# Step codes made piece by piece beside a recurrence, and a reordered copy of the context for the last products of layer 4

## The chip, the cores and the metric

The kernel runs on one core of one Trainium2 chip. A core has five engines that run their own instruction streams and meet at semaphores: PE (matmuls), DVE (vector operations), ACT (functions, and one of the two queues that issue DMAs here), POOL and SP (the other DMA queue). The metric is the device time of one execution in microseconds (us); less is better.

## The reference, cut to what matters

Four batches of 256 rows of 128 numbers go through four layers of attention and four feed-forward parts, each added to x behind a gate. The change touches the third part (alignment of the context with x by dynamic time warping) and the fifth (attention between the 16 heads of one row).

```python
def _dtw_cost(D):                       # R[i,j] = D[i,j] + min(up, left, diagonal)
    ...
        def col_step(left, inp):
            d_ij, up, diag = inp
            r = d_ij + jnp.minimum(jnp.minimum(up, left), diag)
    ...
def _backtrack(R, T1, T2):              # from the last cell to the first
    ...
        choice = jnp.argmin(jnp.stack([cd, cu, cl]))    # diagonal, up, left
    ...
expanded = jnp.zeros((T_large, d)).at[j_idx].add(small[i_idx] * valid)
...
def _L2_xattn_ref(q, k, v):             # q: layernorm(x); k and v: the context
    ...
    qh = q.reshape(B, S, NHEADS, hd)    # 16 heads of 8 numbers, within one row
    scores = jnp.einsum('bsqd,bskd->bsqk', qh, kh) / math.sqrt(hd)   # causal mask over heads
    attn = jax.nn.softmax(scores, axis=-1)
    out = jnp.einsum('bsqk,bskd->bsqd', attn, vh)
```

## The kernel before

All engines' streams are written out by hand; an engine runs its instructions in the order in which they are written, and waits are semaphore counts.

**Layer 1's recurrence.** The table R of each batch is computed from both ends to its middle, so there are eight half tables of 128 rows. Each takes 16 partitions ("lanes"), a lane holding 16 of the 256 columns, and each lane runs two rows behind its left neighbour. That makes 128 + 30 = 158 steps (`SLOTS`) for all lanes at once. One step on DVE is three instructions: the minimum of up and diagonal into `mbh` (L1394), the border column handed to the next lane (L1396), and a scan along the 16 columns into `Rh` (L1402).

**Codes.** After the last step, three DVE instructions over all 158 x 16 cells make a code per cell in `Cw` (L1405 to L1408): 2 for left, 1 for up, 0 for diagonal. SP writes `Cw` to a scratch array `dC` in DRAM (L390) and reads it back into `Cl` with the lanes' lags taken out (L395). PE turns `Cl` in 16 transposes (L712), ACT and DVE copy the two halves out of PSUM into `CT` (L952, L1443), and eight DMAs, four on SP's queue and four on ACT's, bring it into `Cs` (L401, L1072): strips of eight rows on the partitions, 256 columns along the free axis.

Between the codes and the transposes, DVE takes the last rows (`lastr`, sent by four small DMAs) and finds by nine small instructions where the two halves meet (L1423 to L1439).

**Backtracking on DVE.** From `Cs` come a mask `msk` and a penalty `pen` in plain tensor_scalar passes (L1450, L1453) and a first operand `xn` (L1451). For each of the eight rows of a strip a scan (L1456, L1465) carries positions through runs of left steps; between two scans stand two instructions, the penalty added (L1460) and the minimum (L1462). Then a scan over all rows (L1475), a chain over strips (L1482) and over rows (L1492) follow, one instruction after the other. After that PE multiplies with the context (L747) and the experts of layer 1 begin.

**Experts.** For each batch PE runs eight experts in pairs of stages (L782 up, L794 down), ACT applies the relu, and DVE adds up (L1661). Between the additions DVE does layer 4's attention between heads for the batch before: `head_scores` (products L1552, sums L1556), the softmax, `head_values` (products L1590, sums L1595). The last batch's attention between heads stands after the experts, mixed with the next layers' work. L1552 reads the context `cx` as it lies; L1590 reads it with the head index innermost, that is in steps of eight numbers:

```python
kv = cx[:, b * T + t, 0:kk * HD].rearrange("p (k d) -> p d k", d=HD)
own.settle(1)
own(v.tensor_tensor(prs[t], sc2[:, t, 4 * qb:4 * qb + 4, 0:kk].unsqueeze(2)
                    .broadcast_to([P, 4, HD, kk]), kv.unsqueeze(1).broadcast_to([P, 4, HD, kk]), ALU.mult))
```

## Time and profile before

| | us |
|---|---|
| median of 3 runs (lowest, highest) | 567.06 (566.37, 568.18) |
| the profiled execution | 565.48 |
| its span, first to last instruction | 563.7 |
| busy in the span: PE / DVE / ACT / POOL | 342.0 / 397.6 / 149.4 / 45.6 |
| mean granted clock of PE, as a share of full speed | 0.747 |

The span is about 1.8 us shorter than the execution. A busy share says little here: the stages have different limits. From 188 to 277 us hardly anything but DVE and DMAs works (the recurrence and the codes), from 334 to 460 us PE is nearly always busy (experts), and before and after that the engines take turns.

### The profile page before, as it was taken

Reading aid. Unit: us, or ns where it says so; the run is one execution under the profiler, and the core shown is the slowest. Engines: PE = TensorE matmul, PEld = TensorE weight load, DVE = VectorE, ACT = ScalarE, POOL = GpSimd, SP = SyncE. Lnnn points to the kernel's source line nnn. Section 1 sums busy time; section 2 is a strip of 40 time slices with the busy share of each in tenths; the row PEclk is TensorE's granted clock in tenths of the full one; section 3 lists DMA queues with packets and bytes.
Section 4 is the critical chain, followed back from the end, with each engine's and each line's share of the span. In section 5 each row is a group of like instructions: output and inputs, shape, how many; then the busy total and the mean of one; then the engine's idle time right before and its main releaser. Section 6 shows DMA issues by size and latency. Waiting matters only on the chain.

```text
span 563.7 us, 7098 instructions
## 1 busy us (share of the span) xinstructions
PE 342.0 (61%) x2385; PEld 264.9 (47%) x2385; DVE 397.6 (71%) x1546; ACT 149.4 (27%) x293; POOL 45.6 (8%) x67
## 2 busy tenths in 40 slices
PE   2764878797885200000230169999999984488596
PEld 2543546464474100000220159989898962155474
DVE  2687827778226499999469764678999799968620
ACT  2251263441514200000020035355554511022021
POOL 2046000000000000000000002500000000010100
PEclk9956859576797555555585569999999997559895
DMA  5150000000090420000220000000000000000000
GB/s 126 38 157 0 1 1 2 0 2 1 6 292 2 160 55 1 1 1 0 85 38 5 0 0 2 1 2 0 2 1 1 1 2 0 1 0 1 10 10 19
DMA packets 14405, 14.47 MB, mean 26 GB/s; under 512 B 2522, under 2 KB 11040, under 8 KB 14112
## 3 DMA queue, kind: packets, MB, share of 16 engines
q1 hardware_dynamic: 13656, 13.74, 8.3%
q10 hardware_dynamic: 712, 0.27, 0.3%
q8 instruction: 19, 0.31, 0.2%
q14 instruction: 18, 0.15, 0.1%
HBM read 10.60 MB, written 2.81 MB: 24 GB/s over the span
## 4 chain that ended last, share of the span: by engine, by line
PE 45%; DVE 28%; issue 19%; ACT 4%; DMA 2%; POOL 1%; ACTq 0%; SPq 0%; DVEq 0%; POOLq 0%
PE PS L782 10%; PE PS L794 9%; DVE Z L1248 4%; ACT big L1020 3%; PE PS L844 2%; PE PS L555 2%; DVE y L1197 2%; PE PS L876 2%; PE PS L887 2%; PE PS L621 2%; DVE acc L1684 2%; PE PS L484 2%; DVE weff L1352 1%; DVE junk L1482 1%; DVE x L1203 1%
## 5 line engine op out<-in xcount | busy, mean ns | idle before, releaser
L1132 ACT ACTIVATE Z<-PS,b1c 128x256 f32<-128x256 f32 x128 | 53.6, 470 | 50.8 <-PE PS L782 49.9
L782 PE MATMUL PS<-yT,big 128*128 128x256 f32 x256 | 62.2, 387 | 1.9 <-ACT yT L952 1.9
L794 PE MATMUL PS<-big,Z 128*128 128x128 f32 x512 | 62.6, 276 | 0.0
L794 PEld LDWEIGHTS PS<-big,Z 128*128 128x128 f32 x512 | 61.2, 192 | 1.6
L712 PE MATMUL PS<-identb,Dun 128*128 128x128 bf16 x16 | 1.9, 313 | 91.6 <-issue 91.6
L782 PEld LDWEIGHTS PS<-yT,big 128*128 128x128 f32 x256 | 47.1, 194 | 8.3 <-ACT yT L952 3.0
L712 PEld LDWEIGHTS PS<-identb,Dun 128*128 128x128 bf16 x16 | 1.7, 166 | 91.9 <-issue 91.9
L1203 DVE SCALAR_TENSOR_TENSOR x<-PS,gate,x 128x256 f32<-128x256 f32 x20 | 9.6, 481 | 45.7 <-PE PS L587 23.7
L1248 DVE TENSOR_REDUCE Z<-PS 128x4 f32<-128x1024 f32 x32 | 37.9, 1218 | 5.1 <-PE PS L521 4.8
L952 ACT ACTIVATE Z<-PS 128x512 fp32r<-128x512 f32 (+3 forms) x36 | 18.5, 525 | 72.1 <-PE PS L528 39.7
L431 POOL TENSOR_TENSOR rstd<-veps,halfc 128x2 f32<-128x2 f32 x16 | 11.2, 699 | 323.3 <-DVE veps L1189 323.3
L1402 DVE TENSOR_TENSOR_SCAN Z<-Z,Dw 128x17 f32<-128x17 f32 x158 | 30.7, 194 | 8.9 <-DMA Dw<-dD 8.8
L1394 DVE TENSOR_TENSOR Z<-Z 128x16 f32<-128x16 f32 x158 | 27.8, 176 | 5.4
L1197 DVE TENSOR_SCALAR y<-x,mv,rstd 128x128 f32<-128x128 f32 x64 | 23.4, 475 | 11.4 <-POOL rstd L431 10.6
L1020 ACT ACTIVATE big<-PS 128x2048 f32<-128x2048 f32 x16 | 28.7, 1884 | 1.5 <-PE PS L545 1.5
L1661 DVE SCALAR_TENSOR_TENSOR acc<-PS,wts,acc 128x128 f32<-128x128 f32 x64 | 19.3, 342 | 11.8 <-PE PS L794 11.8
L952 ACT ACTIVATE yT<-PS 128x256 f32<-128x256 f32 x24 | 9.1, 392 | 68.8 <-PE PS L484 68.7
L844 PE MATMUL PS<-yzd,yT 128*128 128x512 f32 x32 | 21.6, 804 | 9.4 <-DVEq L1690 9.4
L952 ACT ACTIVATE Dun<-PS 128x1024 bf16<-128x1024 bf16 x1 | 1.0, 1023 | 91.5 <-PE PS L712 91.5
L521 PE MATMUL PS<-qk 32*128 32x256 f32 x128 | 18.9, 402 | 9.8 <-DVE Z L1248 7.7
L474 POOL TENSOR_TENSOR rstd<-veps,halfc 128x2 f32<-128x2 f32 (+1 forms) x13 | 10.0, 771 | 178.6 <-DVE veps L1189 178.6
L484 PE MATMUL PS<-ident,y 128*128 128x128 f32 x56 | 13.9, 351 | 16.6 <-DVE y L1197 14.4
(284 smaller groups left out, 754.8 us busy)
## 6 DMA issues: line engine op xcount, KB each, us to landing
big<-in_L_ffn_W SPq DMA_DIRECT2D x1, 2048.0 KB
dD<-Dun SPq DMA_DIRECT2D x1, 1071.0 KB, 6.8
Dw<-dD SPq DMA_DIRECT2D x1, 1071.0 KB
...
```

Of the source, the lines that this page charges most:

```text
L484: mm = pe.transpose(PS[:, lnbank(L, b), t * P:(t + 1) * P], y[:, b * T + t, :], ident[:])
L782: mm = pe.matmul(PS[:, 2 + 2 * (n % 2) + c // 2, (c % 2) * S:(c % 2 + 1) * S], w1[:, e, c * P:(c + 1) * P], yT[:, b, :], start=True, stop= ...
L794: mm = pe.matmul(PS[:, 6 + n % 2, t * D:(t + 1) * D], hT[:, CH * (n % 2) + c, t * P:(t + 1) * P], w2[:, e, c, :], start=(c == 0), stop=(c ...
L844: pe.matmul(PS[:, EXP[n % 3], :], yT[:, b, t * P:(t + 1) * P], WeT[:, 4 * h:4 * h + 4, :].rearrange("p e d -> p (e d)"), start=True, stop=True
L952: return act.activation(out_, in_, ACT.Copy)
L1020: act.activation(pT[:, t, 2 * NI * jp:2 * NI * (jp + 1), :].rearrange("p (j i) q -> p i j q", j=2), PS[:, at_:at_ + 4, :].rearrange("p i ( ...
L1132: last = act.activation(hT[:, CH * (n % 2) + c, :], PS[:, 2 + 2 * (n % 2) + c // 2, (c % 2) * S:(c % 2 + 1) * S], ACT.Relu, bias=b1c[:, e ...
L1197: ins = v.tensor_scalar(y[:, n, :], x[:, n, :], mv[:, n, 0:1], rstd[:, n:n + 1], ALU.subtract, ALU.mult)
L1248: v.tensor_reduce(mneg[:, jp, t, :].rearrange("p (i c) -> p i c", i=NI)[:, 2 * half:2 * half + 2, 4 * jp:4 * jp + 4:2], PS[:, at_:at_ + 2, ...
L1394: dp(v.tensor_tensor(mbh[:, st, 1:W1C], prev[:, 0:W], prev[:, 1:W1C], ALU.min))
L1402: dp(v.tensor_tensor_scan(Rh[:, st + 1, :], mbh[:, st, :], Dw[:, st, :], BIG, ALU.min, ALU.add))
L1661: ins = v.scalar_tensor_tensor(out=ab[:, t, :], in0=PS[:, 6 + n % 2, t * D:(t + 1) * D], scalar=wts[:, b % 2, t, e:e + 1], in1=ab[:, t, :] ...
```

## The change

- **Codes in pieces.** The 158 steps are cut in 12 pieces: seven of 16, one of 10, three of 8 and a last one of 12. For each of the first 11 PE forms the two differences (least minus diagonal, left minus least) in PSUM by products with the identity and its negative, ACT makes 0/1 of them (Relu with scale -1, then Sign), PE adds them with weights 1 and -2, and ACT copies the result into `Cw`. The last piece is made on DVE as before, on 192 instead of 2528 columns. `minus` and `twob`, the two new weights, are made on DVE in layer 0.
- **No way through DRAM.** As soon as the pieces that a lane needs are in `Cw`, its 128 rows go straight into `Cl`: 16 DMAs of 8 partitions x 4 KB, eight on SP's queue and eight on ACT's. Lanes 10 to 15 need the last piece.
- **Codes as operands.** The new codes are 1 (up), -2 or -1 (left), 0 (diagonal). The copies into `CT` multiply them by `FAR` = 2^14, so that `Cs` itself is the scans' first operand, and `msk` and `pen` go; positions are shifted below zero to fit. The penalty add (L1460) becomes a scalar_tensor_tensor. DVE's copy into `CT` now stands ahead of the nine small instructions.
- **A copy of the context** with the head index innermost, `cxd`, made by ACT once; `head_values` reads it.

```diff
+PIECES = list(range(0, H - 15, 16)) + [H - 6, H + 2, H + 10, H + 18, SLOTS]
+PAIRS = list(zip(PIECES, PIECES[1:]))
+LANES_OF = [[l for l in range(LANES) if lo < G * l + H <= hi] for lo, hi in PAIRS]
...
-            sp.wait_ge(s["codes"], 1)
-            sp.dma_start(dC, Cw[:].rearrange("p s c -> p (s c)")).then_inc(s["codes_w"], 16)
+            for n, lanes in enumerate(LANES_OF):
+                if n + 1 < len(PAIRS):
+                    sp.wait_ge(s["codes"], n + 1)
+                else:
+                    sp.wait_ge(s["codes_e"], 1)
+                for l in lanes[0::2]:
+                    sp.dma_start(Cl[l::LANES].rearrange("p r c -> p (r c)"),
+                                 Cw[l::LANES, G * l:G * l + H, :].rearrange("p r c -> p (r c)")).then_inc(s["cl_r"], 16)
             sp.wait_ge(s["last_s"], 1)
             sp.dma_start(ends_f[0:B], lastr[0:P // 2]).then_inc(s["last_r"], 16)
             sp.dma_start(ends_b[0:B, 1:S + 1], lastr[P // 2:P]).then_inc(s["last_r"], 16)
-            sp.wait_ge(s["codes_w"], 16)
-            sp.dma_start(Cl.rearrange("p r c -> p (r c)"),
-                         bass.AP(tensor=dC.tensor, offset=0,
-                                 ap=[[LANES * SLOTS * W, NP], [SLOTS * W + G * W, LANES], [1, H * W]])
-                         ).then_inc(s["cl_r"], 16)
...
+            for n, (lo, hi) in enumerate(PAIRS[:-1]):
+                cols = (hi - lo) * W
+                least, left = mbh[:, lo:hi, 1:W1C], Rh[:, lo + 1:hi + 1, 0:W]
+                pe.wait_ge(s["own_dp"], 3 * hi)
+                if n >= 2:
+                    pe.wait_ge(s["rl_s"], n - 1)
+                pe.matmul(PS[:, n % 2, 0:cols], ident[:], least, start=True, stop=False)
+                pe.matmul(PS[:, n % 2, 0:cols], minus[:], Rh[:, lo:hi, 0:W], start=False, stop=True)
+                pe.matmul(PS[:, n % 2, cols:2 * cols], ident[:], left, start=True, stop=False)
+                pe.matmul(PS[:, n % 2, cols:2 * cols], minus[:], least, start=False, stop=True).then_inc(s["df_p"], 1)
+                pe.wait_ge(s["sg_s"], n + 1)
+                if n >= 2:
+                    pe.wait_ge(s["codes"], n - 1)
+                pe.matmul(PS[:, 2 + n % 2, 0:cols], identb[:], steps[:, n % 2, 0, 0:cols], start=True, stop=False)
+                pe.matmul(PS[:, 2 + n % 2, 0:cols], twob[:], steps[:, n % 2, 1, 0:cols], start=False, stop=True
+                          ).then_inc(s["cd_p"], 1)
+            pe.wait_ge(s["codes"], len(PAIRS) - 1)
+            pe.wait_ge(s["cl_r"], 16 * LANES)
...
+            for n, (lo, hi) in enumerate(PAIRS):
+                cols = (hi - lo) * W
+                if n + 1 < len(PAIRS):
+                    at = steps[:, n % 2, :, 0:cols]
+                    act.wait_ge(s["df_p"], n + 1)
+                    act.activation(at, PS[:, n % 2, 0:2 * cols].rearrange("p (k m) -> p k m", k=2), ACT.Relu, scale=-1.0
+                                   ).then_inc(s["rl_s"], 1)
+                    act.wait_ge(s["rl_s"], n + 1)
+                    act.activation(at, at, ACT.Sign).then_inc(s["sg_s"], 1)
+                    act.wait_ge(s["cd_p"], n + 1)
+                    copy(Cw[:, lo:hi].rearrange("p s c -> p (s c)"), PS[:, 2 + n % 2, 0:cols]).then_inc(s["codes"], 1)
+                    act.wait_ge(s["codes"], n + 1)
+                else:
+                    act.wait_ge(s["codes_e"], 1)
+                for l in LANES_OF[n][1::2]:
+                    act.dma_start(Cl[l::LANES].rearrange("p r c -> p (r c)"),
+                                  Cw[l::LANES, G * l:G * l + H, :].rearrange("p r c -> p (r c)")).then_inc(s["cl_r"], 16)
...
+            act.wait_ge(s["cl_r"], 16 * LANES)
+            copy(cxd[:], cx[:].rearrange("p n (k d) -> p n d k", d=HD)).then_inc(s["cxd_s"], 1)
...
+                    own(v.tensor_scalar(minus[:], ident[:], -1.0, None, ALU.mult))
+                    own(v.tensor_scalar(twob[:], ident[:], -2.0, None, ALU.mult))
+                    own.settle()
...
-            own(v.tensor_tensor(lfc, Rh[:, 1:SLOTS + 1, 0:W], mbh[:, :, 1:W1C], ALU.is_lt))
-            own(v.tensor_tensor(Cw[:], Rh[:, 0:SLOTS, 1:W1C], Rh[:, 0:SLOTS, 0:W], ALU.is_lt))
-            own.settle()
-            v.scalar_tensor_tensor(out=Cw[:], in0=lfc, scalar=2.0, in1=Cw[:], op0=ALU.mult, op1=ALU.max
-                                   ).then_inc(s["codes"], 1)
+            lo, hi = PAIRS[-1]
+            step = steps[:, 2, :, 0:(hi - lo) * W].rearrange("p k (s c) -> p k s c", c=W)
+            own(v.tensor_tensor(step[:, 0], mbh[:, lo:hi, 1:W1C], Rh[:, lo:hi, 0:W], ALU.is_lt))
+            own(v.tensor_tensor(step[:, 1], Rh[:, lo + 1:hi + 1, 0:W], mbh[:, lo:hi, 1:W1C], ALU.is_lt))
+            own.settle()
+            v.scalar_tensor_tensor(out=Cw[:, lo:hi], in0=step[:, 1], scalar=-2.0, in1=step[:, 0],
+                                   op0=ALU.mult, op1=ALU.add).then_inc(s["codes_e"], 1)
...
+            v.wait_ge(s["clT_p"], 2)
+            v.tensor_scalar(CT.rearrange("p n (l c) -> p (n l) c", c=W)[:, :, W // 2:W],
+                            PS[:, 3, :].bitcast(BF16).rearrange("p (c n) -> p n c", c=W // 2), FAR, None, ALU.mult
+                            ).then_inc(s["ct_s"], 1)
...
-            own(v.tensor_scalar(msk, Cs, -FAR, 1.25 * FAR, ALU.mult, ALU.add))
-            own(v.scalar_tensor_tensor(out=xn[:, 0, :], in0=Cs[:, 0, :], scalar=0.0, in1=iot[:, 0:S],
-                                       op0=ALU.is_gt, op1=ALU.add))
-            own(v.tensor_scalar(pen, Cs, 0.5, 2 * FAR, ALU.min, ALU.mult))
-            own(v.memset(Gp[:, :, 0:1], 0.0))
-            own.settle()
-            own(v.tensor_tensor_scan(Gp[:, 0, 1:S + 1], msk[:, 0, :], xn[:, 0, :], 0.0, ALU.max, ALU.min))
+            own(v.scalar_tensor_tensor(out=xn[:, 0, :], in0=Cs[:, 0, :], scalar=0.0, in1=iom[:, 0:S],
+                                       op0=ALU.not_equal, op1=ALU.add))
+            own(v.memset(Gp[:, :, 0:1], -float(S)))
+            own.settle()
+            own(v.tensor_tensor_scan(Gp[:, 0, 1:S + 1], Cs[:, 0, :], xn[:, 0, :], 0.0, ALU.max, ALU.min))
             own.settle()
             for r in range(1, R):
                 g0, g1 = (r - 1) % 2, r % 2
-                own(v.tensor_tensor(Gx[:], Gp[:, g0, 0:S], pen[:, r, :], ALU.add))
+                own(v.scalar_tensor_tensor(out=Gx[:], in0=Cs[:, r, :], scalar=0.0, in1=Gp[:, g0, 0:S],
+                                           op0=ALU.max, op1=ALU.add))
                 own.settle()
                 own(v.tensor_tensor(Gx[:], Gx[:], Gp[:, g0, 1:S + 1], ALU.min))
                 own.settle()
                 to = Gb[:] if r == R - 1 else Gp[:, g1, 1:S + 1]
-                ins = v.tensor_tensor_scan(to, msk[:, r, :], Gx[:], 0.0, ALU.max, ALU.min)
+                ins = v.tensor_tensor_scan(to, Cs[:, r, :], Gx[:], 0.0, ALU.max, ALU.min)
...
-                    kv = cx[:, b * T + t, 0:kk * HD].rearrange("p (k d) -> p d k", d=HD)
+                    kv = cxd[:, b * T + t, :, 0:kk]
```

What stands on DVE at the end of the recurrence, before (`Z` holds `Rh` and `mbh`, `Y` the last rows):

```order
L1394 TENSOR_TENSOR Z<-Z 128x16
L1402 SCALAR_TENSOR_TENSOR Z<-Z,Dw 128x17
L1405 TENSOR_TENSOR Z<-Z 128x2528
L1406 TENSOR_TENSOR Cw<-Z 128x2528
L1408 SCALAR_TENSOR_TENSOR Cw<-Z,Cw 128x2528
L1411 TENSOR_TENSOR Y<-Z,lastsel 128x256
L1414 TENSOR_REDUCE lastr<-Y 128x16
```

and now, at the same place:

```order
L1444 TENSOR_TENSOR Z<-Z 128x16
L1452 SCALAR_TENSOR_TENSOR Z<-Z,Dw 128x17
L1457 TENSOR_TENSOR Z<-Z 128x192
L1458 TENSOR_TENSOR Z<-Z 128x192
L1460 SCALAR_TENSOR_TENSOR Cw<-Z 128x192
L1463 TENSOR_TENSOR Y<-Z,lastsel 128x256
L1466 TENSOR_REDUCE lastr<-Y 128x16
```

The three instructions over 2528 columns are three over 192.

On ACT, before, from the last copies ahead of the recurrence's end to the DMAs into `Cs` (`Dun` holds `Cl`, `CT` and `Cs`):

```order
L952 ACTIVATE yzd<-PS 128x512 x2
L1065 DMA Y<-lastr 4x16x16
L1066 DMA Y<-lastr 4x16x16
L952 ACTIVATE Dun<-PS 128x128x8
L1072 DMA Dun<-Dun 16x8x256 x4
L952 ACTIVATE We<-PS 128x512 x2
```

and now, from the DMAs of the last piece but two (the other pieces' rows stand ahead of these):

```order
L1106 DMA Dun<-Cw 8x2048 x2
L1096 ACTIVATE Z<-PS 128x2x128
L1099 ACTIVATE Z<-Z 128x2x128
L979 ACTIVATE Cw<-PS 128x128
L1106 DMA Dun<-Cw 8x2048 x5
L1109 DMA Y<-lastr 4x16x16
L1110 DMA Y<-lastr 4x16x16
L1112 ACTIVATE Dun<-PS 128x128x8
L1117 DMA Dun<-Dun 16x8x256 x4
L979 ACTIVATE Cw<-cx 128x1024
L979 ACTIVATE We<-PS 128x512 x2
```

The last piece that ACT works on and five of its eight lane DMAs stand ahead of the two small DMAs of the last rows, and the copy of the context ahead of the copies for layer 6. (Two of the five belong to that piece, three to DVE's.)

On DVE, from the meeting point to the second row's operand, before:

```order
L1439 SCALAR_TENSOR_TENSOR ech<-cross,sides 8x1
L1443 COPY Dun<-PS 128x128x8
L1450 TENSOR_SCALAR Z<-Dun 128x2048
L1451 SCALAR_TENSOR_TENSOR Z<-Dun,iot 128x256
L1453 TENSOR_SCALAR Z<-Dun 128x2048
L1454 MEMSET Gp 128x2
L1456 SCALAR_TENSOR_TENSOR Gp<-Z 128x256
L1460 TENSOR_TENSOR Gx<-Gp,Z 128x256
L1462 TENSOR_TENSOR Gx<-Gx,Gp 128x256
```

and now:

```order
L1496 SCALAR_TENSOR_TENSOR ech<-cross,sides 8x1
L1504 SCALAR_TENSOR_TENSOR Z<-Dun,acc 128x256
L1506 MEMSET Gp 128x2
L1508 SCALAR_TENSOR_TENSOR Gp<-Dun,Z 128x256
L1512 SCALAR_TENSOR_TENSOR Gx<-Dun,Gp 128x256
L1515 TENSOR_TENSOR Gx<-Gx,Gp 128x256
```

Two whole-table passes are gone, the copy from PSUM has moved ahead, and one instruction per row has another kind.

## Rows read from the trace of the kernel before

**Rows 1.** The page: engines' shares of the chain that ended last.

```profile
PE 45%; DVE 28%; issue 19%; ACT 4%; DMA 2%; POOL 1%; ACTq 0%; SPq 0%; DVEq 0%; POOLq 0%
```

**Rows 2.** DVE in order of time (start, length, line, operation; idle before it).

```profile
259.73 0.19 DVE L1402 TENSOR_TENSOR_SCAN Z<-Z,Dw 128x17 f32<-128x17 f32 x1
259.95 2.79 DVE L1405 TENSOR_TENSOR Z<-Z 128x2528 bf16<-128x2528 f32 x1
...
265.48 2.79 DVE L1408 SCALAR_TENSOR_TENSOR Cw<-Z,Cw 128x2528 bf16<-128x2528 bf16 x1
...
272.86 0.41 DVE L1423 TENSOR_TENSOR Y<-Y 8x256 f32<-8x256 f32 x1 [2.87 <-DMA Y<-lastr]
...
279.56 1.23 DVE L1443 COPY Dun<-PS 128x1024 bf16<-128x1024 bf16 x1 [3.17 <-PE PS L712]
286.88 1.23 DVE L1450 TENSOR_SCALAR Z<-Dun 128x2048 f32<-128x2048 bf16 x1 [6.09 <-DMA Dun<-Dun]
288.02 0.42 DVE L1451 SCALAR_TENSOR_TENSOR Z<-Dun,iot 128x256 f32<-128x256 bf16 x1
...
289.10 0.70 DVE L1456 TENSOR_TENSOR_SCAN Gp<-Z 128x256 bf16<-128x256 f32 x1
289.83 0.29 DVE L1460 TENSOR_TENSOR Gx<-Gp,Z 128x256 bf16<-128x256 bf16 x1
```

**Rows 3.** DVE's first scan of the recurrence.

```profile
190.71 0.19 DVE L1402 TENSOR_TENSOR_SCAN Z<-Z,Dw 128x17 f32<-128x17 f32 x1 [8.77 <-DMA Dw<-dD]
```

**Rows 4.** SP's queue in the same stretch: the read from DRAM.

```profile
271.24 0.63 SPq L395 DMA_DIRECT2D Dun<-dC  x1
```

**Rows 5.** ACT's queue in the same stretch: DMA issues.

```profile
269.29 1.47 ACTq L1065 DMA_DIRECT2D Y<-lastr  x1
270.79 0.57 ACTq L1066 DMA_DIRECT2D Y<-lastr  x1
...
280.82 2.83 ACTq L1072 DMA_DIRECT2D Dun<-Dun  x4
```

**Rows 6.** PE after the step codes.

```profile
277.63 1.90 PE L712 MATMUL PS<-identb,Dun 128*128 128x128 bf16 x16 [91.57 <-issue]
...
281.13 1.06 PE L726 MATMUL PS<-yzd,cxT 128*128 128x128 f32 x4
```

**Rows 7.** The page: groups by line (busy us, mean ns of one; idle before, releaser).

```profile
L1132 ACT ACTIVATE Z<-PS,b1c 128x256 f32<-128x256 f32 x128 | 53.6, 470 | 50.8 <-PE PS L782 49.9
L782 PE MATMUL PS<-yT,big 128*128 128x256 f32 x256 | 62.2, 387 | 1.9 <-ACT yT L952 1.9
```

**Rows 8.** DVE instructions by line, all shapes of a line together.

```profile
L1661 DVE SCALAR_TENSOR_TENSOR acc<-PS,wts,acc 128x128 f32<-128x128 f32 x64 | 19.3, 342 | 11.8 <-PE PS L794 11.8
...
L1590 DVE TENSOR_TENSOR prod<-yzd,cx 128x128 f32<-128x128 f32 (+3 forms) x16 | 11.6, 725 | 0.1
...
L1352 DVE SCALAR_TENSOR_TENSOR weff<-ads,wB,weff 128x128 f32<-128x128 f32 x7 | 7.8, 1112 | 0.2
...
L1552 DVE TENSOR_TENSOR prod<-y,cx 128x128 f32<-128x128 f32 (+3 forms) x16 | 7.7, 484 | 0.1
```

**Rows 9.** Busy time of each engine, 42 to 52 us (layer 0).

```profile
42.00:52.00 10.00, 2.16 (x26) 0.99 (x19) 9.61 (x14) 0.60 (x2) 9.16 (x11) 0.67 0.00 0
```

**Rows 10.** DVE and PE at the end of the last batch's experts.

```profile
456.60 2.05 PE L794 MATMUL PS<-big,Z 128*128 128x128 f32 x16
...
460.12 0.60 DVE L1661 SCALAR_TENSOR_TENSOR acc<-PS,wts,acc 128x128 f32<-128x128 f32 x2
```

**Rows 11.** PE in the tail.

```profile
494.28 2.07 PE L859 MATMUL PS<-Z,wqp 128*128 128x256 f32 x4 [5.28 <-DVE Z L1700]
```

**Rows 12.** DVE after layer 0's first batch.

```profile
54.62 0.87 DVE L1317 SCALAR_TENSOR_TENSOR qk<-Z,spl,PS 128x256 fp32r<-128x256 f32 x2 [2.27 <-issue]
```

**Rows 13.** Loads of ACT's function tables.

```profile
173.48 1.28 ACT L1045 ACT_TABLE_LOAD   x1
...
385.40 1.28 ACT L1091 ACT_TABLE_LOAD   x1
```

45 lines of the change are left out of this document (23 added, 22 removed).

## The prediction

> **What bounds the kernel now.** I read the page first: the chain that ended last runs 45% on PE and 28% on DVE, and 19% of it is "issue" [rows 1], most of which is one wait of PE, 91.57 us long, that ends at 277.63 [rows 6]. So the chain through DVE and the DMAs before 277.63 is hidden behind the word "issue", and I followed it in the timelines of DVE, SP and ACT. The reader should see there: the last scan of the recurrence ends at 259.92; three instructions over 2528 columns fill DVE to 268.27; the way through DRAM and the transposes ends with a copy at 279.56; DVE then waits 6.09 us for the DMAs into Cs and starts again at 286.88 [rows 2]. From there to the experts DVE works without another long wait. In those 27 us DVE is the bound only up to 268.27; afterwards it is DMA latency, two hops of it. In the experts PE is the bound: its up-matmuls idle 1.9 us in total over 256 [rows 7]. DVE takes over only late in the last batch, and in the tail.
>
> **The codes.** Before, DVE needs 268.27 - 259.95 = 8.3 us after the last scan for 2528 columns, 1.10 ns per column [rows 2]. Three instructions over 192 columns remain. The nearest price is 0.29 to 0.42 us for 256 columns [rows 2]; I take 0.33 each, 1.0 in all. Cw is complete at 260.95, 7.3 us earlier. The other eleven pieces must not be late. The last of them can start when step 146 of 158 ends: from the first scan at 190.71 to the last at 259.73 are 157 steps of 0.44 us [rows 2, 3], so 12 steps before 259.92, at 254.65. Four f32 products of 128 columns took 1.06 us [rows 6]; two ACT passes and a copy at no more than 0.47 [rows 7], two short products at no more than 0.3, and some 0.1 per hand-over make 3.4: 258.05, then two DMA issues per queue, 259.5. That is 1.4 us before the last piece's own DMAs, on each queue. The pieces before it come every 3.5 us and cost ACT 1.4, a wait for PE and one or two issues, 3.2 at most. So the 11 pieces cost nothing on the path; if this cover were gone, the lane DMAs would start late by what is missing, one for one.
>
> **The transfer.** Before, it is 277.63 - 268.27 = 9.36 us from the codes to PE. Now three DMAs on each queue follow the last code. Four issues took 2.83 on ACT and one 0.63 on SP [rows 4, 5], so I put 0.7 for each and 2.1 for three: 263.05. (ACT's first issue after a pause took 1.47 [rows 5]; here two of its own have just gone out, so I leave that as 0.8 of upper range.) From the end of an issue to the use of its data the trace shows three cases: 1.5 us for the small last-row DMAs (last issue ends 271.36, used at 272.86 [rows 2, 5]), 3.2 us for the eight DMAs into Cs (280.82 + 2.83 = 283.65 to 286.88 [rows 2, 5]), and 5.8 us for the read from DRAM (271.87 to 277.63 [rows 4, 6]). None of them is eight partitions of 4 KB from SBUF to SBUF. The lanes' six late DMAs hold 192 KB, those into Cs 512 KB, the small ones 16 KB; I take 2.2, nearest to the small ones, and keep 1.5 and 5.8 for the range. PE starts at 265.25 instead of 277.63: 12.4 us earlier in all, of which 5.1 are the transfer.
>
> A rule that speaks against this part: the Trainium skill, page "DMA: Bandwidth & Descriptors", section "Why a DMA increments its semaphore by 16 and not by 1", says that a DMA spreads over the largest number of engines up to 16 that divides the outer size on both sides, so that eight partitions use eight engines, always the lowest ones. By its figure of about 27 GiB/s per engine the six late DMAs' 24 KB per engine are 0.85 us instead of 0.42, an estimate; the sum would be 0.4 us worse. No row of this trace shows such a DMA.
>
> **What queues behind it.** SP and ACT issue the last rows' four small DMAs behind the lanes' (two each): they end about 264.4 and land near 265.9. DVE does not ask for them before the copy out of PSUM, which stands ahead of them now: PE's transposes take from 277.63 to 279.56, 1.93 us [rows 2, 6], that copy and its hand-over 1.26 (279.56 to 280.82 [rows 2, 5]), so the DMAs into Cs start at 268.45. The nine small instructions (272.86 to 279.56 - 3.17 = 276.39, so 3.5 us [rows 2]) run under the 6.06 us of those DMAs (280.82 to 286.88). They end near 272.0 and Cs is there at 274.5: hidden, with 2.5 us to spare. ACT's copy of the context, 1,024 numbers per partition, comes after its share of the issues, and delays only copies for layer 6, for which this path does not wait. It costs nothing.
>
> **Opening the scans.** From 286.88 to the first scan at 289.10 DVE makes msk, xn and pen, 2.22 us [rows 2]. Only xn remains, 0.42 and a hand-over: 0.48. This saves 1.74. The seven penalty adds go from tensor_tensor in bf16, 0.29, to scalar_tensor_tensor; the one over 256 columns with an immediate scalar took 0.42 [rows 2]. That is 7 x 0.13 = 0.9 back; bounds are 0 and, at 0.47 with hand-over, 1.3. The eight scans read Cs in bf16 now instead of msk in f32. No row here shows such a pair; kind and type together make 0.13 in the adds, so I allow 1.0 either way for the eight and take nothing.
>
> Up to the experts the sum is -12.4 - 1.74 + 0.9 = -13.2 us.
>
> **The copy of the context.** The products of head_values took 725 ns on the mean, those of head_scores, over as many elements and shapes, 484 [rows 8]; they differ in the step at which the context is read. There are 16 of each on prod and as many on the other buffer, eight of them per batch: 8 x 0.241 = 1.93 us per batch. In the batches with PE-bound experts this hides. In the last batch's experts DVE adds up at 460.12, while PE's last products end at 456.60 + 2.05 = 458.65 [rows 10]; so 1.4 of the 1.93 counts, the rest becomes a wait for PE. The tail's batch stands on DVE's path: PE waits 5.28 us for it until 494.28 [rows 11]; all 1.93 counts. Together -3.3, bounds 0 and -3.9.
>
> **Layer 0.** minus and twob, two passes over 128 columns and a wait, about 0.7 us by the 0.29 for 256 columns [rows 2] and the neighbours' hand-overs, fall in a pause of DVE of 2.27 us [rows 12]: nothing. Without that pause they would cost their 0.7.
>
> **Sum.** -13.2 - 3.3 = -16.5. The profiled execution took 565.48, its span 563.7; 547.2 + 1.8 around it is 549.0. That execution is 1.6 us below the median of the runs, 567.06; so I predict 550.6 for the median.
>
> **Rivals.**
> (a) The lane DMAs land late. Eight partitions of 4 KB behave like the DRAM read, 5.8 us instead of 2.2: the path grows by 3.6, and the time is 554.2. For it: that read also moved 4 KB rows and was the slowest of the three. Against it: it read DRAM just written, and moved 2.7 times as much.
> (b) The reordered copy gives nothing, because the products are slow for another reason, or the tail gives it back in a wait for PE: 550.6 + 3.3 = 553.9. Against it: the two lines differ in nothing but that operand's step and the order of the broadcast. For it: PE's products are slow in the tail (0.52 us for 256 columns at 494.28 [rows 11], 0.387 on the mean in the experts [rows 7]), and where engines take turns a part may be lost in a wait.
> (c) Slower: the recurrence itself stretches, because PE and ACT now read and write beside it, where before nothing did. Place: the 158 steps on DVE. It decides from 16.5/158 = 0.104 us per step, 0.44 to 0.54; twice that gives 567 + 16.5 = 583.6. For it: seven DVE instructions in layer 0 took 1,112 ns each, where others of the same kind and shape took 342 [rows 8]. Against it: POOL was busy 9.16 of the 10 us there [rows 9], and the change puts nothing on POOL; PE and ACT worked too, but they work beside DVE in the experts as well, where the 342 were measured.
> (d) ACT reloads its function tables for each piece, since Sign is new beside Relu and Copy. A load is 1.28 us [rows 13]; two per piece make ACT's share 4 us plus issues, over the 3.5 us period, and the last pieces end some 4 us late: 554.6. Against it: after the load for the square root, the experts' Relu [rows 7] and the copies ran from 173.48 to the load at 385.40 without another [rows 13], so cheap functions do not force one. The Trainium skill, page "ScalarE: Activation LUTs", section "Table sets: the hidden batching unit", names relu, copy, identity and abs as members of every set, but not Sign; by that alone the question stays open.
>
> **Chances.** The forecast, 548.5 to 552.7: 0.72. (a) 0.10, (b) 0.06, (c) 0.04, (d) 0.02; the remaining 0.06 lies below 548.5. Range for 8 in 10: from 547.4 (landing in 1.5: -0.7; adds for nothing: -0.9; scans -1.0; all of both batches' products: -0.6) to 554.6 (a, b and d). A measurement of this kernel can tell 0.3%, 1.7 us, from no change. Faster by more than that: all but (c), so 0.95; within it 0.02; slower 0.03.
>
> **What would show it.** In the profile after: the last scan still near 259.9 with 0.44 per step (else c); three DVE instructions over 192 columns ending near 261.0; PE's 16 transposes starting near 265.3 (near 269: a); the first scan near 275.0; the penalty adds at 0.42; the head_values products at the mean of the head_scores products, 484 (else b); four table loads of ACT (else d). The forecast is wrong if the transposes start after 268, or if the stretch from the experts' start to the end does not shorten by 2 to 4 us.

## The result, and the profile after

The changed kernel takes 549.42 us (median of four runs, 546.79 to 556.94) beside 566.71 for the kernel before in the same comparison: a ratio of 0.968, 95% interval 0.963 to 0.972. One of the four, 556.94, counts as a slow run and is not in the ratio. The profiled execution took 548.91, its span 547.1; before, 565.48 and 563.7.

The chain that ended last no longer has 19% of "issue" in it; what had been hidden behind that word is now followed through DVE and the DMAs [rows 1]:

```profile
PE 47%; DVE 37%; DMA 6%; ACT 5%; issue 3%; ACTq 1%; POOL 1%; SPq 0%; DVEq 0%; POOLq 0%
```

DVE from the last scan of the recurrence to the end of the row loop, to be read against [rows 2]. Three instructions of 0.36 us stand where three of 2.79 stood; the copy out of PSUM comes before the small instructions; between the wait for the DMAs (2.75) and the first scan of the way back (276.54) there is one pass and no mask:

```profile
261.45 0.19 DVE L1452 TENSOR_TENSOR_SCAN Z<-Z,Dw 128x17 f32<-128x17 f32 x1
261.68 0.36 DVE L1457 TENSOR_TENSOR Z<-Z 128x192 bf16<-128x192 f32 x1
261.96 0.35 DVE L1458 TENSOR_TENSOR Z<-Z 128x192 bf16<-128x192 f32 x1
262.34 0.36 DVE L1460 SCALAR_TENSOR_TENSOR Cw<-Z 128x192 bf16<-128x192 bf16 x1
...
268.61 1.23 DVE L1475 TENSOR_SCALAR Dun<-PS 128x1024 bf16<-128x1024 bf16 x1 [3.98 <-PE PS L739]
...
276.02 0.42 DVE L1504 SCALAR_TENSOR_TENSOR Z<-Dun,acc 128x256 f32<-128x256 bf16 x1 [2.75 <-DMA Dun<-Dun]
...
276.54 0.69 DVE L1508 TENSOR_TENSOR_SCAN Gp<-Dun,Z 128x256 bf16<-128x256 bf16 x1
277.27 0.42 DVE L1512 SCALAR_TENSOR_TENSOR Gx<-Dun,Gp 128x256 bf16<-128x256 bf16 x1
...
287.75 2.27 DVE L1527 SCALAR_TENSOR_TENSOR Z<-Dun,Dw 128x2048 f32<-128x2048 bf16 x1
```

ACT, PE and the queues in the same stretch, which answer to [rows 4 to 6]: the eleventh piece's copy into `Cw` ends at 260.16, 1.5 us before the last scan does; ACT's last three lane DMAs of L1106 are out at 264.90; the transposes start at 266.60; the DMAs into `Cs` are issued from 269.87; the copy of the context costs ACT 2.04:

```profile
259.88 0.28 ACT L979 ACTIVATE Cw<-PS 128x128 bf16<-128x128 f32 x1 [0.49 <-PE PS L732]
...
260.18 4.72 ACTq L1106 DMA_DIRECT2D Dun<-Cw  x5
...
266.60 1.90 PE L739 MATMUL PS<-identb,Dun 128*128 128x128 bf16 x16 [6.76 <-DMA Dun<-Cw]
...
269.87 2.83 ACTq L1117 DMA_DIRECT2D Dun<-Dun  x4
...
272.74 2.04 ACT L979 ACTIVATE Cw<-cx 128x1024 f32<-128x1024 f32 x1 [4.03 <-issue]
```

DVE's groups by line (busy us, mean ns of one; idle before), for [rows 8]: `head_values` (L1647) now takes what `head_scores` (L1607) takes, 483 instead of 725. The experts' additions (L1718) take what they took (344 and 342), but DVE waits longer for PE ahead of them, 13.1 us in all instead of 11.8:

```profile
L1718 DVE SCALAR_TENSOR_TENSOR acc<-PS,wts,acc 128x128 f32<-128x128 f32 x64 | 19.4, 344 | 13.3 <-PE PS L821 13.1
...
L1607 DVE TENSOR_TENSOR prod<-y,cx 128x128 f32<-128x128 f32 (+3 forms) x16 | 7.7, 484 | 0.1
...
L1647 DVE TENSOR_TENSOR prod<-yzd,Cw 128x128 f32<-128x128 f32 (+3 forms) x16 | 7.7, 483 | 0.1
```

PE at the end of the last batch's experts and in the tail, for [rows 10, 11]: the wait behind the last products is 1.08 instead of 2.50, the wait before the tail's first retention products (`wqp`, L859 and now L886; the expectations call them the tail's up-products) 3.92 instead of 5.28. Before:

```profile
461.15 0.68 PE L834 MATMUL PS<-ber,Dw 8*128 8x128 f32 x4 [2.50 <-DVE lgs L1608]
461.76 4.13 PE L844 MATMUL PS<-yzd,yT 128*128 128x512 f32 x6
```

After:

```profile
445.73 2.05 PE L821 MATMUL PS<-big,Z 128*128 128x128 f32 x16
448.87 0.68 PE L861 MATMUL PS<-ber,Dw 8*128 8x128 f32 x4 [1.08 <-DVE lgs L1665]
...
479.65 2.08 PE L886 MATMUL PS<-Z,wqp 128*128 128x256 f32 x4 [3.92 <-DVE Z L1757]
```

Cut into stretches, each the difference of two starts or ends in the timelines of the profiled executions (the last batch's first addition is the row `acc<-PS,gms,Y` on DVE, L1684 and now L1741; the expectations call it the last fold):

| from ... to | before | after | difference | forecast |
|---|---|---|---|---|
| start ... first scan of the recurrence | 190.71 | 192.33 | +1.62 | 0 |
| ... end of its last scan | 69.21 | 69.31 | +0.10 | 0 |
| ... first transpose of the codes | 17.71 | 4.96 | -12.75 | -12.4 |
| ... first scan of the way back | 11.47 | 9.94 | -1.53 | -1.7 |
| ... first up-product of the experts | 45.22 | 45.72 | +0.50 | +0.9 |
| ... first bias product of the experts | 5.11 | 6.43 | +1.32 | 0 |
| ... first product after the experts | 121.72 | 120.18 | -1.54 | -1.4 |
| ... first retention products | 33.13 | 30.78 | -2.35 | -1.9 |
| ... start of the last batch's first addition (DVE) | 23.72 | 21.77 | -1.95 | 0 |
| ... end of the span | 45.7 | 45.7 | 0 | 0 |

The five stretches that have a term in the forecast give -17.67 where it had -16.5; the others, which had none, give +1.09. Why they move is seen in PE's granted clock. Layer 0's last products, 148 to 156 us, of before and of after (busy time of PE, PEld, DVE, ACT and POOL; then the granted clock, the DMA share and GB/s):

```profile
148.00:156.00 8.00, 6.61 (x74) 3.85 (x66) 2.95 (x15) 1.89 (x5) 0.70 (x1) 0.93 0.16 31
```

```profile
148.00:156.00 8.00, 7.90 (x51) 3.91 (x44) 2.89 (x14) 1.48 (x4) 0.69 (x1) 0.50 0.01 2
```

The execution of the changed kernel reached this place 1.7 us earlier, and then ran it at half speed (0.50, the level of 1.2 GHz), the other at 0.93. In the 8 us ahead of it both had stood at 0.50, PE busy for 6.42 us of them in the changed kernel and for 6.16 in the one before. That lost it the lead and more. From the experts' first up-product to the first bias product the granted clock is 0.59 after and 0.75 before.

### The profile page after: what moved, and what is told of

Read it like the earlier page. It is cut to its first block, busy times and chain, and to the rows that moved or that the text cites. A ratio compares the mean times of both kernels' runs of the same rounds, so it can differ in the third digit from the quotient of the medians.

```text
span 547.1 us, 7398 instructions
## 1 busy us (share of the span) xinstructions
PE 381.8 (70%) x2495; PEld 291.1 (53%) x2495; DVE 382.9 (70%) x1547; ACT 167.1 (31%) x327; POOL 45.6 (8%) x67
## 4 chain that ended last, share of the span: by engine, by line
PE 47%; DVE 37%; DMA 6%; ACT 5%; issue 3%; ACTq 1%; POOL 1%; SPq 0%; DVEq 0%; POOLq 0%
PE PS L809 11%; PE PS L821 11%; DVE Z L1295 4%; DVE Z L1452 4%; DVE Z L1446 3%; ACT big L1047 3%; PE PS L563 3%; DVE Z L1444 3%; PE PS L629 2%; DMA Dw<-dD 2%; DVE acc L1741 2%; PE PS L903 2%; DVE y L1244 2%; PE PS L914 2%; DMA dD<-Dun 2%
## 5 line engine op out<-in xcount | busy, mean ns | idle before, releaser
L809 PE MATMUL PS<-yT,big 128*128 128x256 f32 x256 | 63.4, 392 | 1.9 <-ACT yT L979 1.9
L1718 DVE SCALAR_TENSOR_TENSOR acc<-PS,wts,acc 128x128 f32<-128x128 f32 x64 | 19.4, 344 | 13.3 <-PE PS L821 13.1
L871 PE MATMUL PS<-yzd,yT 128*128 128x512 f32 x32 | 18.9, 713 | 10.6 <-DVEq L1747 10.6
L724 PE MATMUL PS<-Z,ident 128*128 128x256 f32 (+2 forms) x22 | 10.5, 575 | 21.0 <-DVE Z L1452 20.8
L1446 DVE STREAM_SHUFFLE Z<-Z 128x1 f32<-128x1 f32 x157 | 23.8, 151 | 0.0
L563 PE MATMUL PS<-big,Z 128*32 128x256 f32 x256 | 23.7, 534 | 0.0
```

The costliest lines, as they stand in the source:

```text
L563: mm = pe.matmul(PS[32 * i:32 * (i + 1), 4 + jp, jj * S:(jj + 1) * S], vaug[:, kt, h, :], pT[:, kt, h, :], start=(kt == 0), stop=(kt == T ...
L809: mm = pe.matmul(PS[:, 2 + 2 * (n % 2) + c // 2, (c % 2) * S:(c % 2 + 1) * S], w1[:, e, c * P:(c + 1) * P], yT[:, b, :], start=True, stop= ...
L1446: dp(v.stream_shuffle(mbh[:, st + 1, 0:1], prev[:, W:W1C], shift))
L1718: ins = v.scalar_tensor_tensor(out=ab[:, t, :], in0=PS[:, 6 + n % 2, t * D:(t + 1) * D], scalar=wts[:, b % 2, t, e:e + 1], in1=ab[:, t, :] ...
```

## The experiments

**The copy of the context alone**, in the kernel before.

```diff
+            act.wait_ge(s["cl_r"], 16)
+            copy(cxd[:], cx[:].rearrange("p n (k d) -> p n d k", d=HD)).then_inc(s["cxd_s"], 1)
...
-                    kv = cx[:, b * T + t, 0:kk * HD].rearrange("p (k d) -> p d k", d=HD)
+                    kv = cxd[:, b * T + t, :, 0:kk]
```

> The kernel before, with one part of the change alone: ACT makes the head-innermost copy of the context, and head_values reads it. Theory A (the edit is worth what the shorter products save on the path): products at 484 ns instead of 725; the last batch's experts end 1.4 us earlier, the tail's batch 1.9 to 2.4; from the experts' start to the end 3.3 to 3.8 us less, median 563.2 (562.3 to 564.0). Theory B (more comes with it: PE idles less in the tail and its granted clock between the last head products and the next up-products rises from 0.63, as in the changed kernel, where that stretch alone became 2.0 us shorter): 5.5 us less, 561.2. Theory C (the shorter products become waits for PE): within 1 us of 566.7.

Measured: 562.91 (eight runs), ratio 0.991 (0.988 to 0.995). The products' line, and PE after the experts and in the tail:

```profile
L1595 DVE TENSOR_TENSOR prod<-yzd,Cw 128x128 f32<-128x128 f32 (+3 forms) x16 | 7.8, 484 | 0.1
```

```profile
464.99 0.68 PE L835 MATMUL PS<-ber,Dw 8*128 8x128 f32 x4 [1.08 <-DVE lgs L1613]
...
495.77 2.07 PE L860 MATMUL PS<-Z,wqp 128*128 128x256 f32 x4 [3.92 <-DVE Z L1705]
```

484 ns; the wait before the first product after the experts 1.08; from there to the retention products 495.77 - 464.99 = 30.78, to the hundredth what the whole change shows. So 1.42 and 2.35 come with this edit: theory A. But 0.48 of the 2.35 is PE's clock in the first execution of the kernel before. In its second execution, shown further below, this stretch took 32.65 instead of 33.13, because the same six products behind that first one took 2.84 instead of 4.13, at a granted clock of 1.00 (463 to 468 us) instead of 0.72 (461 to 466):

```profile
464.41 2.84 PE L844 MATMUL PS<-yzd,yT 128*128 128x512 f32 x6
```

Beside that execution the edit is worth 1.43 and 1.87, 3.3 in all. The stretch behind it took 23.14, not 21.77, so B falls as a consequence of the edit.

**All codes at the end, the direct way kept.**

```diff
-            for n, (lo, hi) in enumerate(PAIRS[:-1]):
...
+            own(v.tensor_tensor(Cw[:], mbh[:, :, 1:W1C], Rh[:, 0:SLOTS, 0:W], ALU.is_lt))
+            own(v.tensor_tensor(lfc, Rh[:, 1:SLOTS + 1, 0:W], mbh[:, :, 1:W1C], ALU.is_lt))
...
+            act.wait_ge(s["codes_e"], 1)
+            for l in range(1, LANES, 2):
+                act.dma_start(Cl[l::LANES]...
```

> The changed kernel, but all codes are made on DVE after the last scan, by the same three formulas over 2528 columns; nothing of PE and ACT lies beside the recurrence; the 16 lanes still go straight to their place, eight DMAs on each queue. Theory A (the pieces gain twice, since they also let ten of the 16 DMAs go out early): 8.3 us for the codes, then eight issues of 0.72 on a queue, 5.8, and 1.7 until they have landed: the transposes start 15.8 us after the last scan instead of 4.96 in the changed kernel and 17.7 before; median 549.4 + 10.8 = 560.2 (558.5 to 562). Theory B (the direct way is quick whatever goes before it, 3.9 us): 12.2 us after the last scan, 556.7. Theory C (PE and ACT beside the recurrence cost it time): the last scan ends 1 us or more earlier after the first than in the changed kernel, where it is 69.04 us.

Measured: 562.28 (ten runs), ratio 0.993 (0.989 to 0.996). DVE, the two queues and PE from the last scan:

```profile
260.54 0.19 DVE L1418 TENSOR_TENSOR_SCAN Z<-Z,Dw 128x17 f32<-128x17 f32 x1
...
266.29 2.79 DVE L1426 SCALAR_TENSOR_TENSOR Cw<-Z,Cw 128x2528 bf16<-128x2528 bf16 x1
...
269.11 5.34 SPq L398 DMA_DIRECT2D Dun<-Cw  x8
269.12 6.46 ACTq L1072 DMA_DIRECT2D Dun<-Cw  x8
...
277.26 1.04 PE L718 MATMUL PS<-identb,Dun 128*128 128x128 bf16 x8 [90.68 <-DMA Dun<-Cw]
```

The codes are complete at 269.08, 8.35 after the last scan; eight issues per queue end on ACT at 275.58; PE starts 1.68 later, 16.5 after the last scan. So theory A: without the pieces, the direct way itself saves only 1.2 of the 12.75 us, because 16 issues cost on the two queues nearly what the way through DRAM cost. ACT's eight issues took 6.46, not the 5.8 that the expectation had, and the median lies 0.3 above its range. The recurrence took 69.35 with nothing of PE and ACT beside it and 69.31 with it, so C falls.

**The pieces kept, the way through DRAM put back.**

```diff
+            sp.dma_start(dC, Cw[:].rearrange("p s c -> p (s c)")).then_inc(s["codes_w"], 16)
...
+            sp.wait_ge(s["codes_w"], 16)
+            sp.dma_start(Cl.rearrange("p r c -> p (r c)"),
+                         bass.AP(tensor=dC.tensor, offset=0, ap=...)).then_inc(s["cl_r"], 16)
```

> The changed kernel with the codes in pieces, but the way of the kernel before through DRAM: one write of all codes after the last piece, one read with the lags taken out. Theory A (the way through DRAM is worth its difference, and nothing behind it waits for something else): the transposes start 1.0 + 9.36 = 10.4 us after the last scan instead of 4.96; 5.4 us more, median 554.8 (553 to 556.5). Theory B (the small instructions of DVE or the last rows are late anyway): under 2 us more, 550 to 551.

Measured: 555.42 (four runs), ratio 0.978 (0.970 to 0.986). SP's read, and PE:

```profile
266.45 0.63 SPq L404 DMA_DIRECT2D Dun<-dC  x1
...
272.80 1.90 PE L740 MATMUL PS<-identb,Dun 128*128 128x128 bf16 x16 [11.53 <-DMA Dun<-dC]
```

From the last scan (262.37) to the transposes 10.43: theory A. The read's issue ends at 267.08 and its data are used 5.72 later, as before.

**Mask and penalty put back.**

```diff
+            own(v.tensor_scalar(msk, Cs, 1.0, 0.0, ALU.mult, ALU.add))
+            own(v.tensor_scalar(pen, Cs, 0.0, 1.0, ALU.max, ALU.mult))
...
-                own(v.scalar_tensor_tensor(out=Gx[:], in0=Cs[:, r, :], scalar=0.0, in1=Gp[:, g0, 0:S],
-                                           op0=ALU.max, op1=ALU.add))
+                own(v.tensor_tensor(Gx[:], Gp[:, g0, 0:S], pen[:, r, :], ALU.add))
```

> The changed kernel with the mask and the penalty of before made on DVE from the new codes (mask in f32 over all rows, penalty in bf16), scans and adds reading those. Theory A (the sizes of the prediction): 1.7 us more from the arrival of the codes to the first scan, 0.13 less in each of seven adds, scans unchanged: +0.8 us in that stretch; median 550.2, which the median alone does not tell from 549.4. Theory B (the scans gain or lose by the type of their first operand): a scan over 256 columns other than 0.69 us, and the stretch from the first scan to the end of the chain over rows other by more than 0.9 + 0.3 us.

Measured: 554.68 (four runs, 548.47 to 555.08), 4.5 above what theory A had. In the profiled execution, 555.02, most of the excess lies where the edit does nothing: the recurrence starts 4.0 later than in the changed kernel, the stretch before the last batch's first addition is 2.2 longer and that at the experts' start 1.3 shorter. What held up the other two runs near 555 isn't known, so the median does not test the theory, and what follows rests on one trace. DVE from the arrival of the codes:

```profile
280.31 1.23 DVE L1505 TENSOR_SCALAR Z<-Dun 128x2048 f32<-128x2048 bf16 x1 [2.71 <-DMA Dun<-Dun]
...
281.79 0.69 DVE L1508 TENSOR_SCALAR Z<-Dun 128x2048 bf16<-128x2048 bf16 x1
...
282.53 0.70 DVE L1511 TENSOR_TENSOR_SCAN Gp<-Z 128x256 bf16<-128x256 f32 x1
283.26 0.29 DVE L1515 TENSOR_TENSOR Gx<-Gp,Z 128x256 bf16<-128x256 bf16 x1
```

2.22 from arrival to first scan, 1.68 more from the transposes to that scan (11.62); from there to the end of the row loop 10.27 instead of 11.21. Net +0.74 in these stretches: theory A. A scan takes 0.69 or 0.70 with either type: B falls.

**The two kernels once more**, unchanged.

> The changed kernel once more, for a second execution beside the first. Theory A (the 1.7 us by which the recurrence started later than before, at 192.33 instead of 190.71, are the luck of one execution: PE stood at its lower clock for the 32 products of the scores' last block, 10.11 us for two blocks instead of 6.6): those blocks take 6.6 here and the recurrence starts between 189 and 196, anywhere. Theory B (the two new passes of layer 0 cause it): 192.0 to 192.7 again, and the two blocks 10 us again. Both: from the last scan to the transposes 4.96, from there to the first scan of the way back 9.94, median 549.4 within 1.5.

> The kernel before once more, for a second execution of it beside the first. Theory A (the start of the recurrence and the clock at the start of the experts and in the tail differ between executions of one kernel by several us): the first scan anywhere from 189 to 196, the stretch from the first up-product to the first bias product 5.1 or 6.4, that from the tail's up-products to the last fold 21.8 or 23.7 to 24.0, while the stretches that the change touches repeat to 0.1: 17.71 from the last scan to the transposes, 11.47 to the first scan of the way back, 33.13 from the last experts to the tail's up-products. Theory B (they belong to the kernel before): 190.7, 5.11 and 23.72 again.

Measured: 548.43 (six runs), ratio 0.967 (0.962 to 0.972), and 568.08 (one run). The changed kernel repeats 4.95 and 9.94; its recurrence starts at 192.08 and the blocks take 9.46, so for this pair theory B is as good. The kernel before repeats 17.86 and 11.49, the first 0.15 off where 0.1 was expected; 32.65 instead of 33.13 misses by more, as shown above, and the stretches at the experts' start (5.56) and in the tail (24.15) lie outside both values given for each. Its recurrence starts 1.8 us later than in its first execution:

```profile
192.50 0.19 DVE L1402 TENSOR_TENSOR_SCAN Z<-Z,Dw 128x17 f32<-128x17 f32 x1 [8.83 <-DMA Dw<-dD]
```

So the first scan differs by 1.8 us between two executions of one kernel, and it is not the two new passes: with them it came at 191.38 in the run with all codes at the end, without them at 195.47 in the run with the copy alone. All thirteen executions (blocks: layer 0's last two groups of 32 products; pause: PE at 160 to 163 waiting for nothing that the trace names; bias: first up-product to first bias product; fold: the first retention products to the last batch's first addition), in us:

| execution | blocks | pause | first scan | bias | fold |
|---|---|---|---|---|---|
| before | 6.7 | 0 | 190.71 | 5.11 | 23.72 |
| before, again | 6.6 | 1.4 | 192.50 | 5.56 | 24.15 |
| after | 10.1 | 0 | 192.33 | 6.43 | 21.77 |
| after, again | 9.5 | 0 | 192.08 | 5.11 | 23.96 |
| copy alone | 6.6 | 3.0 | 195.47 | 6.25 | 23.14 |
| codes at the end | 6.7 | 0 | 191.38 | 6.28 | 21.76 |
| through DRAM | 6.6 | 1.6 | 192.77 | 6.31 | 21.77 |
| mask kept | 6.7 | 3.0 | 196.31 | 5.17 | 23.99 |
| loads later | 6.8 | 0.2 | 192.10 | 6.45 | 21.76 |
| third queue | 10.1 | 0 | 193.26 | 6.39 | 21.77 |
| both | 10.1 | 0 | 192.74 | 6.53 | 21.77 |
| short series | 9.5 | 0 | 193.10 | 6.23 | 23.14 |
| long series | 6.7 | 2.6 | 195.61 | 5.12 | 23.96 |

The ten executions of the changed kernel and its variants have the same instructions of PE and DVE up to the blocks, and half of them ran these in 6.6 to 6.8 us, half in 9.5 to 10.1: the edit does not decide it. The three executions without the new passes were all quick, which is too few to say that the passes leave the odds alone. Executions with quick blocks and no pause start the recurrence at about 191 (192.10 in the one with a pause of 0.2), those with slow blocks, or with a pause of 1.4 to 1.6, at 192 to 193, those with a longer pause after 195. And where the experts begin slower (6.2 to 6.5 instead of 5.1 to 5.6), the tail is 0.6 to 2.4 us quicker; what ties the two together stays open.

**The experts' loads later, a third queue, and both.** These runs try what the pauses come from, and whether the issues are on the path.

```diff
-            sp.wait_ge(s["pv_p"], 2 * B)
-            sp.dma_start(w1, ...)
...
             sp.dma_start(slots[:, EARLY * W1C:], skew[:, :, EARLY * W1C:]).then_inc(s["d_r1"], 16)
+            sp.wait_ge(s["d_r1"], 16)
+            sp.dma_start(w1, ...).then_inc(s["ld_big"], 16)
```

```diff
-                for l in lanes[0::2]:
+                for l in lanes[0::3 if n + 1 == len(PAIRS) else 2]:
...
+            for l in LANES_OF[-1][2::3]:
+                pool.dma_start(Cl[l::LANES]...).then_inc(s["cl_o"], 16)
```

> The changed kernel, but SP issues the two loads of the experts' weights (4 MB) behind the second half of the recurrence's distances, near 205 us, instead of near 154, where PE still works on layer 0 and the distances. Theory A (the instructions that PE fetches come by the same DMA engines and stand behind these loads: pauses of PE of 0 to 3.0 us in which it waits for nothing that the trace shows, followed by the lower clock, were seen at 160 to 163 us in three of six executions): no such pause, PE's distances at the full clock, the recurrence starts at 190 or 191 at the latest and the median falls by 1 to 4 us, to 545.5 to 548.5. Theory B (the pauses have another cause): they appear here too, and the median stays at 549.4 within 1. Theory C (the loads collide with the recurrence's distances or with the codes instead): the step of the recurrence grows from 0.44, or the experts start later, by over 1 us.

> The changed kernel with a third queue: of the six DMAs of the lanes that need the last piece, and of the eight DMAs of the codes' strips, POOL issues two each, and SP and ACT one less each in most places. Theory A (the issues one behind the other are on the path, 0.7 us each): the transposes start 4.3 us after the last scan instead of 4.96, the first scan of the way back 9.2 after them instead of 9.94; 1.4 us less, 548.0. Theory B (POOL's own issue takes longer than what is saved): both stretches as long as before or longer, 549.4 or more.

> The late loads and the third queue together. If both theories A hold: the recurrence starts by 191, the transposes 4.3 us after its end, median 544 to 547. If only the late loads count: 545.5 to 548.5; if neither: 549.4.

Measured: 548.53, 550.30 and 549.45 (six runs each; ratios 0.968, 0.970 and 0.968, all within 0.963 to 0.974): no difference from the changed kernel that these medians can tell. With the loads at their old place (the run with the mask kept), PE and the window of its pause:

```profile
163.35 0.42 PE L630 MATMUL PS<-cxT,yzd 128*32 128x128 f32 x1 [2.95 <-issue]
```

```profile
160.00:164.00 4.00, 1.05 (x25) 0.73 (x20) 0.00 (x0) 0.00 (x0) 0.00 (x0) 0.89 1.05 341
```

and with the loads later:

```profile
160.70 0.30 PE L630 MATMUL PS<-cxT,yzd 128*32 128x128 f32 x1 [0.23 <-issue]
```

```profile
160.00:164.00 4.00, 3.77 (x74) 2.81 (x66) 0.30 (x1) 0.00 (x0) 0.00 (x0) 1.00 0.02 4
```

The DMA share falls from 1.05 to 0.02 and the pause from 2.95 to 0.23, in executions in which PE came to this place at the same time within 0.1 us. Of the seven executions with quick blocks and early loads five had a pause of 1.4 us or more; the one with quick blocks and late loads had 0.2. That speaks for theory A as to the pause, on one execution; full DMA engines alone do not make one, for two of the seven had none. Its time does not follow: the first scan came at 192.10, with PE's distances at a granted clock of 0.50 from 176 to 180 us (0.87 in the run with all codes at the end, which started at 191.38), and the median did not move; where the blocks are slow there is no pause to save. The recurrence took 69.05, so C falls.

With the third queue, from the codes' last instruction:

```profile
260.87 3.71 SPq L402 DMA_DIRECT2D Dun<-Cw  x4
...
263.04 0.36 DVE L1470 SCALAR_TENSOR_TENSOR Cw<-Z 128x192 bf16<-128x192 bf16 x1
...
264.03 1.39 POOL L475 DMA_DIRECT2D Dun<-Cw  x2 [90.88 <-DVE Cw L1470]
...
267.20 1.05 PE L749 MATMUL PS<-identb,Dun 128*128 128x128 bf16 x8 [6.67 <-DMA Dun<-Cw]
```

POOL's two issues begin 0.63 after the codes are complete, where SP's and ACT's queues go on at once, and end 0.8 after SP's. The transposes start 4.86 after the last scan instead of 4.96, the first scan of the way back 9.80 after them instead of 9.94. A saving of 0.2 of the 1.4, and no faster median: theory A falls, and B's reason, POOL's own issue, is what the rows show.

**Keeping PE's clock up ahead of the experts.**

```diff
+            for _ in range(9):
+                pe.matmul(PS[:, 0, 0:256], ident[:], w1[:, 0, 0:256], start=True, stop=True)
```

The long series has 36 such products of 512 columns ahead of the spreading product and seven behind it.

> The changed kernel with nine products more on PE, whose result nothing reads (identity by the experts' weights, 128 x 256 f32, 0.47 us each at the lower clock, into a bank of PSUM that is free), between the product that spreads the strips' ends, at 305, and PE's next work, at 310.6. PE had waited 25 us there, and after the wait its 48 products at 313.5 and the first experts run at a granted clock of 0.64 and 0.83. Theory A (4 us of work bring the clock back, and the gain stays): the 48 products take 2.3 instead of 4.6, the stretch from the first up-product to the first bias product 5.1 or less instead of 6.4, the tail after the last experts unchanged: 2 to 3.6 us less, 545 to 547. Theory B (the clock's rises and falls are only moved: in executions whose experts begin at 5.1, the stretch from the up-products of the tail to the last fold took 24.0 instead of 21.8): the early gain is given back there, 547.5 to 549. Theory C (4 us are too little): nothing moves, 548.5 to 549.4.

> The same with 36 products of 128 x 512 in the 25 us in which PE waits for the chain over strips, and seven more behind the spreading product, so that PE hardly rests between the codes' transposes and the experts. Theory A: the clock is at its upper level from about 290 on; the 48 products take 2.3, the first experts 4.5 or less, 545 us or a little below. Theory B: again given back in the tail, 547.5 to 549. A series that is too long delays the spreading product itself, which then shows as a wait of DVE for PE at 305 and makes the kernel slower by the excess.

Measured: 549.58 (six runs), ratio 0.970 (0.965 to 0.975), no gain; and 556.91, 7.5 us slower. PE with the short series, and with the long one:

```profile
305.92 5.63 PE L762 MATMUL PS<-big,ident 128*128 128x256 f32 x18
...
313.77 3.13 PE L776 MATMUL PS<-c,Dun 128*128 128x128 bf16 x48 [1.87 <-DVE Dun L1565]
...
321.20 3.78 PE L811 MATMUL PS<-yT,big 128*128 128x256 f32 x8 [0.47 <-ACT yT L981]
```

```profile
283.54 31.17 PE L759 MATMUL PS<-big,ident 128*128 128x512 f32 x72 [0.24 <-ACT f L983]
314.64 0.38 PE L761 MATMUL PS<-ones,Y 8*128 8x1 f32 x2
...
323.44 2.74 PE L778 MATMUL PS<-c,Dun 128*128 128x128 bf16 x41 [1.88 <-DVE Dun L1567]
```

Short: the 48 products take 3.13 instead of 4.62 and the experts start 1.55 earlier, but the first of them still take 3.78, and the tail's stretch 23.14 instead of 21.77. This execution, 546.45, was the quickest of the six; their median shows no gain and lies above the ranges of all three theories. The gain ahead of the experts speaks against theory C. The longer tail is what theory B has, but 23.14 and 23.96 were also taken without the series (the copy alone; the changed kernel again), so that the series gives its gain back is not shown. Long: 36 products take 31.17 us, 0.87 each, in a wait of 25, so the spreading product comes at 314.64, some 6 us later than DVE's part would let it (28.4 after the first scan of the way back elsewhere, 308.5 here); from that scan to the experts it is 5.0 us more, and the tail's stretch takes 23.96. The gain of the clock, 2.74 for the 48 products (41 of them are in the trace) and 5.12 for the first experts, is smaller. No version beat the changed kernel.

## Why the prediction was right, and what was luck

- **The codes: right.** Predicted 7.3 us earlier; 8.35 became 262.70 - 261.64 = 1.06, so 7.29. The eleven pieces cost nothing: their last one ended 0.4 later against the last scan than I had put (1.5 instead of 1.9 ahead) and still 2.5 before the last codes.
- **The transfer: right, the landing mis-sized.** Three issues took 2.20 (262.70 to 264.90; I had 2.1). "I take 2.2, nearest to the small ones" was too long: 1.70, and 1.68 in the run with all codes at the end. Rival (a), 5.8, is out. The Trainium skill's rule on eight engines (page "DMA: Bandwidth & Descriptors", section "Why a DMA increments its semaphore by 16 and not by 1") would have made it 0.4 worse, by the prediction's estimate. In the trace each of the first two lane DMAs is 16 packets, eight of 4 KB and eight under 512 bytes, which fits eight engines but names none; a loss of 0.4 cannot be read from a landing that was 0.5 shorter than put.
- **What queues behind it: right.** The small instructions end at 273.28, the DMAs into `Cs` 6.16 after their first issue (6.06), 2.75 to spare (2.5). ACT's copy of the context took 2.04, twice two copies of 512 out of PSUM without the reordering (1.06), and nothing waited for it.
- **Opening the scans: right.** With the mask 1.68 more (1.74), the adds 0.94 less (0.9), scans at 0.69 or 0.70 either way.
- **The copy of the context: right, and the surplus is luck.** Products at 483, and 1.42 in the last experts (1.4). "The rest becomes a wait for PE" holds, on DVE's side: DVE, which before went from the first product to the gates without a pause, now waits 0.32 for PE, and its last addition starts at 447.82, when PE's last products have just ended (447.78):

```profile
444.77 0.61 DVE L1718 SCALAR_TENSOR_TENSOR acc<-PS,wts,acc 128x128 f32<-128x128 f32 x2 [0.32 <-PE PS L821]
...
447.82 0.61 DVE L1718 SCALAR_TENSOR_TENSOR acc<-PS,wts,acc 128x128 f32<-128x128 f32 x2
```

  The tail gained 2.35 instead of 1.93, but 0.48 of that is the clock of one execution of the kernel before; 1.87 is left, and 3.3 in all, as forecast. Rival (b) is out.
- **Rivals (c) and (d): out.** The step stayed 0.44 (69.31 for 157 steps and a scan). ACT loaded tables four times, as before: Sign (L1099) ran eleven times between the second load and the third.

```profile
174.75 1.28 ACT L1072 ACT_TABLE_LOAD   x1
...
374.65 1.28 ACT L1138 ACT_TABLE_LOAD   x1
```

  The Trainium skill, page "ScalarE: Activation LUTs", section "Table sets: the hidden batching unit", leaves Sign out of its list of functions in every set; here it cost no load beside Relu and copies.
- **"Layer 0 nothing": right as to the passes, but the stretch moved.** DVE's pause that was to take the two passes in shrank from 2.27 to 1.87, and the work behind it started 3.03 us after the end of `weff` instead of 3.02:

```profile
53.37 0.87 DVE L1364 SCALAR_TENSOR_TENSOR qk<-Z,spl,PS 128x256 fp32r<-128x256 f32 x2 [1.87 <-issue]
```

  The forecast had no term for PE's clock. +1.62 before the recurrence, +1.32 at the start of the experts and -1.95 in the tail go with its level, and differ as much between executions of one kernel. They added up to +0.99.
- **The total: partly luck.** That the forecast span (547.2) met the measured one (547.1) is the sum of terms that were 1.2 us too careful, 0.5 of it the clock in the tail, and of stretches without a term that took 1.1 back. What sets the clock's level at each place stays open.
- **One of its signs of being wrong came up.** By its last line the forecast was to be wrong if the stretch from the experts' start to the end did not shorten by 2 to 4 us. It shortened by 4.5 (229.4 to 224.9). The mechanism stands, since 3.3 of it is the copy and the rest, within 0.1, the stretches that go with the clock (+1.32, -1.95 and -0.48). The sign took in stretches that vary by 2 us between executions and could not have told.
- **The median.** I had added 1.6 us, by which the profiled execution of before lay under its median; for the changed kernel that distance is 0.5, so 549.4 came instead of 550.6.
